# Mixture-of-experts stage with three tile sizes in mixed order, a reordered router, and one block for retention, experts and end

### Which function is being tuned?

```python
def _L0_ffn_ref(x, W1, b1, W2, b2, Wa, Wb):        # x: layer norm of (128, 32, 256); Wa: (8, 256, 1024), Wb: (8, 1024, 256)
    pooled = x.mean(axis=1)
    h = jnp.tanh(pooled @ W1 + b1)                 # W1: (256, 64)
    logits = h @ W2 + b2                           # W2: (64, 8)
    probs = softmax(logits)
    top_p, top_i = jax.lax.top_k(probs, 3)
    top_w = top_p / top_p.sum(axis=-1, keepdims=True)
    w = jnp.einsum('bk,bke->be', top_w, one_hot(top_i, 8))
    zone_outputs = jnp.zeros_like(x)
    for e in range(8):
        z = gelu(x @ Wa[e]) @ Wb[e]                # gelu in its tanh form
        zone_outputs = zone_outputs + z * w[:, e, None, None]
    return x + zone_outputs

x = x + _L0_xattn_ref(_layernorm(x), ctx, ...)
x = x + _L0_attn_ref(_layernorm(x), ...)           # retention
x = x + _L0_ffn_ref(_layernorm(x), ...)
```

### What does the change do?

- There are three kinds of tile: 16 batches (B, 19 of them), 8 (M, 9) and 4 (S, 8), in the order `S BBMBBMB` and seven times `BMBS`; 408 slots in all. B and M are split as before; S has buffers of its own and multiplies in plain fp32, once per product, without any splitting.
- The router compares logits instead of probabilities, places the slots by a scan over the three kinds, and writes two plans: a short one for the first S and the first B (20 slots), then the whole one. The slots' weights are worked out after the plans, and their matmuls stand on TensorE behind the first S. The load of a table for gelu stands at the router's end.
- The quarters of the weights are ordered 0, 2, 1, 3, and the first half of the hidden columns, not of the contraction, makes a quarter of the up matrix. The last high quarter of an M is made by ScalarE (before: by VectorE, for tiles of 8); ScalarE's last normalise moves behind the tanh.
- The seed of `acc` (the store from columns to `acc`) is issued after the weight loads of the first two tiles (before: in the middle stage).
- The tiles are written out one by one (before: loops over most of them). Where the kind changes between split and plain, the last two down products of the tile before stand together behind the second up product.
- The rows for the end are read back into the set of weights that the last split tile doesn't use. Middle, experts and end are functions in one block.

```diff
-UNIT, SLOTS = 8, 16
-UNITS = (TOP * B + E * (UNIT - 1)) // UNIT
-SMALL = 9
-BIG = (UNITS - SMALL) // 2
+KINDS = "BMS"
+SIZE = dict(B=16, M=8, S=4)
+ORDER = "S" + "BBMBBMB" + "BMBS" * 7
...
+        dve.wait_ge(lg_done, 1)
+        done(dve.tensor_copy(logits[:, :], psLg))
+        dve.tensor_tensor(above[:, :, 0, :], by_j(logits[:, :]), by_e(logits[:, :]), ALU.is_gt)
+        done(dve.tensor_tensor(above[:, :, 1, :], by_j(logits[:, :]), by_e(logits[:, :]), ALU.is_equal))
+        done(dve.tensor_tensor(above[:, :, 1, :], above[:, :, 1, :], lower[:, :, :], ALU.mult))
+        done(dve.reduce_sum(rank[:, :], above[:, :, :, :].rearrange("p e h j -> p e (h j)"), AX.X))
+        dve.tensor_scalar(picked[:, :], rank[:, :], float(TOP), None, ALU.is_lt).then_inc(picked_ready, 1)
...
+        done(dve.tensor_tensor_scan(out=flat(ends), data0=flat(m.region), data1=flat(parts), initial=0.0,
+                                    op0=ALU.max, op1=ALU.add))
...
+        dve.tensor_tensor(hot_first[:, :, :], slot_k[:, :].unsqueeze(2).to_broadcast([P, TOP, FIRST]),
+                          m.first_no[:, :].unsqueeze(1).to_broadcast([P, TOP, FIRST]), ALU.is_equal).then_inc(first_ready, 1)
+        for k in range(TOP):
+            dve.tensor_scalar(hot[k][:, :], slot_no[:, :], slot_k[:, k:k + 1], None, ALU.is_equal).then_inc(hot_ready, 1)
+            if k == 0:
+                dve.wait_ge(first_done, 1)
+                to_plan(m.plan_first, psFirst, FIRST)
...
+        return a[:, :, k * FF // 2:(k + 1) * FF // 2] if k < 2 else b[:, (k - 2) * FC // 2:(k - 1) * FC // 2, :]
...
+        for t in range(TILES):
+            load(t)
+            if t == 1:
+                route.parts["seed"](sp)
...
+        for w, t in enumerate(WIDE):
+            if w + 1 < len(WIDE):
+                set_free(pool, w + 1)
+                for k in PARTS[0:3]:
+                    lo_part(pool, w + 1, k)
+            if t + 1 < TILES and not is_wide(t + 1):
+                gather_own(t + 1)
+            if w + 2 < len(WIDE):
+                gather_wide(w + 2, size(WIDE[w + 2]))
...
+        def gelu_own(t, fc):
...
+            act.activation(own_h[fc % 4][:, :], psH[fc % 4][:, 0:NS], ACT.Gelu_apprx_tanh).then_inc(gelu_done, 1)
...
+            w = wide_of(t) + 1
+            for fc in range(FC):
+                gelu_wide(t, fc)
+                if w < len(WIDE) and fc == 2:
+                    high_x(w)
+                if w < len(WIDE) and 3 <= fc < 7:
+                    high_w(w, PARTS[fc - 3])
...
+                if fc == 2:
+                    begin_combine(t - 1)
+                if 2 <= fc < 2 + PIECES:
+                    combine(t - 1, v, fc - 2)
+                if fc == 4 and w < len(WIDE):
+                    low_x(w)
+                if fc == 7 and w < len(WIDE):
+                    lo_part(dve, w, PARTS[3])
...
+                for dc in range(DC):
+                    last = pe.matmul(out, own_a[:, dc, fc * P:(fc + 1) * P], cols_s[:, dc, :], start=(dc == 0),
+                                     stop=(dc == DC - 1))
+            last.then_inc(up_done, 1)
...
+        for t in range(TILES):
+            other = t > 0 and is_wide(t) != is_wide(t - 1)
+            for fc in range(FC):
+                up(t, fc)
+                if t > 0 and fc < 2 and not other:
+                    down(t - 1, FC - 2 + fc)
+                if t > 0 and fc == 1 and other:
+                    down(t - 1, FC - 2)
+                    down(t - 1, FC - 1)
+                    if t == 1:
+                        route.parts["slot_weights"](pe)
+                if fc >= 2:
+                    down(t, fc - 2)
```

More of the change, by code:

```diff
@@ L25, with fits, slot_of @@
 FC = FF // P
-UNIT, SLOTS = 8, 16
-UNITS = (TOP * B + E * (UNIT - 1)) // UNIT
-SMALL = 9
-BIG = (UNITS - SMALL) // 2
[L33 to L38, removed]
+KINDS = "BMS"
+SIZE = dict(B=16, M=8, S=4)
+ORDER = "S" + "BBMBBMB" + "BMBS" * 7
+NUM = {k: ORDER.count(k) for k in KINDS}
+BASE = dict(B=0, M=NUM["B"] * SIZE["B"], S=NUM["B"] * SIZE["B"] + NUM["M"] * SIZE["M"])
+NSLOT = sum(NUM[k] * SIZE[k] for k in KINDS)
+TILES = len(ORDER)
+NSTEP = B // SIZE["S"]
+WIDE = [t for t in range(TILES) if ORDER[t] != "S"]
+def fits():
+    for fours in range(TOP * B // 4, (TOP * B + 3 * E) // 4 + 1):
+        for ones in range(E + 1):
+            for twos in range(E + 1):
+                if (fours - ones - 2 * twos) % 4 == 0 and fours >= ones + 2 * twos:
+                    mids = twos + 2 * max(0, (fours - ones - 2 * twos) // 4 - NUM["B"])
+                    if ones + 2 * max(0, mids - NUM["M"]) > NUM["S"]:
+                        return False
+    return True
+assert fits()
+FIRST = SIZE["S"] + SIZE["B"]
 COLS = NG * P
-PAD = UNIT * T
+PAD = SIZE["S"] * T
+def slot_of(t):
+    return BASE[ORDER[t]] + SIZE[ORDER[t]] * ORDER[:t].count(ORDER[t])
 def wait_for(eng, sem, count):
@@ L552, in tables @@
     m.expert_no = new.sb("expert_no", [P, E])
-    m.steps = [new.sb(f"steps{n}", [P, NSTEP]) for n in range(2)]
+    m.step_no = new.sb("step_no", [P, NSTEP])
+    m.width, m.region = new.sb("width", [P, 3, E]), new.sb("region", [P, 3, E])
+    m.lens = new.sb("lens", [P, 4, E])
+    m.in_part = new.sb("in_part", [P, 4, E])
     m.router_loaded = new.sem("router_loaded")
@@ L588, in tables @@
+        done(pool.memset(m.region[:, :, :], 0.0))
+        for i, k in enumerate(KINDS):
+            pool.memset(m.region[:, i, 0:1], float(BASE[k]))
+        pool.memset(m.lens[:, 0, :], 0.0)
+        pool.memset(m.in_part[:, 0, :], 1.0)
+        pool.memset(m.in_part[:, 3, :], 0.0)
     m.load_router, m.build_tables = load, build
@@ L949, in experts, with on_pool, rstd @@
-def experts(nc, new, m, psum, wa, wb, x3_out):
+    def on_pool(pool):
+        pool.memset(pool_w[:, :, :], 0.0).then_inc(pads_made, 1)
+        pool.memset(xnT[:, :, 0:PAD], 0.0)
+        pool.memset(m.acc[:, :, 0:PAD], 0.0).then_inc(pads_made, 1)
+        def rstd(i):
+            pool.wait_ge(ag_done, i + 1)
+            wait_for(pool, rstd_done, i)
+            pool.tensor_scalar(var_eps[:, :], bn2_c[:, :, i, 1], EPS, None, ALU.add).then_inc(eps_added, 1)
+            pool.wait_ge(eps_added, i + 1)
+            pool.tensor_tensor(norm[:, i, 0, :], var_eps[:, :], m.minus_half4[:, :], ALU.pow).then_inc(rstd_done, 1)
+        for i in range(NCH):
+            if i not in ON_DVE:
+                pool.wait_ge(q_scaled, i + 1)
+                pool.tensor_tensor(x_c[:, :, i, :], x_c[:, :, i, :], q_c[:, :, i, :], ALU.add) \
+                    .then_inc(x3_by_pool, 1)
+            if i > 0:
+                rstd(i - 1)
+        rstd(NCH - 1)
@@ new lines, in slot_weights, with on_act, normalise, copy_turned @@
+    def slot_weights(pe):
+        for k in range(TOP):
+            pe.wait_ge(wide_ready, k + 1)
+            for h in range(2):
+                last = pe.matmul(psW, wide[k][h][:, :], hot[k][:, :], start=(k + h == 0), stop=(k + h == TOP))
+        last.then_inc(w_done, 1)
+    def on_act(act):
+        def normalise(i):
+            act.wait_ge(nmr_done, i + 1)
+            wait_x3(act, i)
+            for j in range(C):
+                act.activation(q_c[:, j, i, :], x_c[:, j, i, :], ACT.Identity,
+                               bias=norm[:, i, 1, j:j + 1], scale=norm[:, i, 0, j:j + 1]).then_inc(xn_done, 1)
+        def copy_turned(k):
+            act.wait_ge(xn_turned, k + 1)
+            i, h = k // 2, k % 2
+            act.activation(xnT_c[:, :, 2 * h:2 * h + 2, i, :],
+                           psX[k % 4][:, :].rearrange("p (c g n) -> p c g n", c=DC, g=2), ACT.Copy).then_inc(xn_copied, 1)
+        for i in range(NCH - 1):
+            normalise(i)
+            if i > 0:
+                for k in range(2 * i - 2, 2 * i if i < NCH - 2 else 2 * i - 1):
+                    copy_turned(k)
+        act.wait_ge(m.router_loaded, 64)
+        act.wait_ge(h_done, 1)
+        act.activation(hid[:, :], psH, ACT.Tanh, bias=b1_sb[:, :]).then_inc(hid_ready, 1)
+        copy_turned(2 * NCH - 5)
+        normalise(NCH - 1)
+        act.wait_ge(nmx_ready, 1)
+        act.activation(ex[:, :], logits[:, :], ACT.Exp, bias=nmx[:, :]).then_inc(ex_ready, 1)
+        for k in range(2 * NCH - 4, 2 * NCH):
+            copy_turned(k)
+        act.activation(spare[:, :], m.minus_half[:, :], ACT.Gelu_apprx_tanh)
@@ L957, in experts @@
+    return Stage(on_pool, on_sp, on_pe, on_act, on_dve, seed=seed, slot_weights=slot_weights, copy_weights=copy_weights)
+PIECES = SIZE["S"]
+def experts(nc, new, m, psum, wa, wb, x3_out, route):
     sb, sem = new.sb, new.sem
-    N = SLOTS * T
+    N = SIZE["B"] * T
+    NS = SIZE["S"] * T
+    pair = lambda name, shape, i: [sb(f"{name}{h}{i}", shape, F32R) for h in ("hi", "lo")]
+    own_a, own_b = sb("own_a", [P, DC, FF]), sb("own_b", [P, FC, D])
     raw_a, raw_b = sb("raw_a", [P, DC, FF]), sb("raw_b", [P, FC, D])
-    pair = lambda name, shape, n: [[sb(f"{name}{h}{i}", shape, F32R) for h in ("hi", "lo")] for i in range(n)]
@@ L961, in experts @@
```

(204 more changed lines are left out.)

780 lines of the change are left out of this document (302 added, 478 removed).

### What does the profiler show before the change?

One profiled execution on the slowest core, in us unless ns is written; L12 is line 12 of the kernel. 1 busy time (PEld: TensorE's weight loads), 2 busy tenths in 40 slices (PEclk: granted clock), 3 DMA queues, 4 the chain that ended last, 5 costly groups with the idle time before them and its releaser, 6 DMA issues. The chain is left out here.

```text
span 990.6 us, 20700 instructions
## 1 busy us (share of the span) xinstructions
PE 907.9 (92%) x5754; PEld 748.6 (76%) x5754; DVE 555.4 (56%) x1440; ACT 567.8 (57%) x1074; POOL 474.9 (48%) x765
## 2 busy tenths in 40 slices
PE   6799999999937299999999999999999999998895
PEld 4578777887614178888888888888888888888885
DVE  1466666666666634555555445555554555666665
ACT  4366655665418266666666556666655566566650
POOL 3122222222155075555666565566665656577740
PEclk9999999999958589999999999999999999999998
DMA  8755444554013843222333322223333222454556
GB/s 281 243 157 173 150 143 146 166 162 149 1 65 107 263 141 106 86 85 85 93 109 97 112 97 85 85 85 106 106 100 109 87 85 88 127 166 156 167 179 224
DMA packets 83336, 128.07 MB, mean 129 GB/s; under 512 B 3810, under 2 KB 58210, under 8 KB 83042
## 3 DMA queue, kind: packets, MB, share of 16 engines
q1 hardware_dynamic: 83298, 127.61, 40.5%
HBM read 115.02 MB, written 8.39 MB: 125 GB/s over the span
## 5 line engine op out<-in xcount | busy, mean ns | idle before, releaser
L1133 DVE TENSOR_TENSOR h_lo<-pair,h_hi 128x512 fp32r<-128x512 f32 (+1 forms) x256 | 153.0, 611 | 285.2 <-ACT pair L1104 151.7
L1103 ACT ACTIVATE h_hi<-pair 128x512 fp32r<-128x512 f32 (+1 forms) x256 | 137.6, 537 | 235.9 <-PE pair L1168 235.9
L1020 POOL TENSOR_TENSOR wa_lo<-raw_a,wa_hi 128x1024 fp32r<-128x1024 f32 x62 | 149.9, 2417 | 158.8 <-ACT wa_hi L1094 158.8
L1168 PE MATMUL pair<-x_hi,wa_hi 128*128 128x512 f32 (+1 forms) x512 | 185.2, 362 | 11.6 <-DVE x_lo L1149 11.6
L1181 PE MATMUL pair<-h_hi,wb_hi 128*128 128x512 f32 (+1 forms) x512 | 185.9, 363 | 10.8 <-DVE h_lo L1133 10.8
L1168 PE MATMUL pair<-x_lo,wa_hi 128*128 128x512 f32 (+1 forms) x512 | 184.9, 361 | 0.0
L1168 PE MATMUL pair<-x_hi,wa_lo 128*128 128x512 f32 (+1 forms) x512 | 184.8, 361 | 0.0
L1181 PE MATMUL pair<-h_lo,wb_hi 128*128 128x512 f32 (+1 forms) x512 | 184.0, 359 | 0.0
L1181 PE MATMUL pair<-h_hi,wb_lo 128*128 128x512 f32 (+1 forms) x512 | 183.9, 359 | 0.0
L1020 POOL TENSOR_TENSOR wb_lo<-raw_b,wb_hi 128x1024 fp32r<-128x1024 f32 x55 | 144.5, 2644 | 18.3 <-ACT wb_hi L1094 18.3
L1104 ACT ACTIVATE pair<-pair 128x512 f32<-128x512 f32 (+1 forms) x256 | 136.5, 533 | 0.0
(11 more groups left out here) (206 smaller groups left out, 1198.3 us busy)
## 6 DMA issues: line engine op xcount, KB each, us to landing
acc<-in_ctx_dram SPq DMA_DIRECT2D x32, 1024.0 KB
raw_a<-in_L_ffn_Wa_dram SPq DMA_DIRECT2D x64, 512.0 KB, 3.4
raw_b<-in_L_ffn_Wb_dram SPq DMA_DIRECT2D x64, 512.0 KB, 3.9
x_all<-in_x_dram SPq DMA_DIRECT2D x8, 512.0 KB, 6.6
xnT<-in_ctx_dram SPq DMA_DIRECT2D x32, 128.0 KB
out_dram<-x_all SPq DMA_DIRECT2D x8, 512.0 KB, 3.0
acc<-xnT SPq DMA_DIRECT2D x2, 2048.0 KB, 11.7
x_rest<-out_dram SPq DMA_DIRECT2D x1, 1536.0 KB, 11.1
```

The costliest lines, as they stand in the source:

```text
L1020: eng.tensor_tensor(part_of(k, wa_s[q][1], wb_s[q][1]), part_of(k, raw_a, raw_b), part_of(k, wa_s[q][0], wb_s[q][0]).bitcast(F32), ALU.sub ...
L1103: act.activation(h_s[fc % 4][0][:, 0:w], hidden, ACT.Gelu_apprx_tanh).then_inc(gelu_done[fc], 1)
L1133: dve.tensor_tensor(lo, psH[fc % 4][:, 0:w], hi.bitcast(F32), ALU.subtract).then_inc(h_lo[fc], 1)
L1168: last = pe.matmul(psH[fc % 4][:, 0:w], wa_s[r][a][:, dc, fc * P:(fc + 1) * P], x_s[r][b][:, dc, 0:w], start=(n == 0), stop=(n == 2 * len( ...
```

### How fast was the old version?

| | |
|---|---|
| median of 3 runs | 993.06 us (992.65 to 993.29) |
| the profiled execution: its time, its span | 992.3 us, 990.6 us |
| TensorE (PE) busy | 907.9 us, 92% of the span |
| VectorE (DVE), ScalarE (ACT), GpSimd (POOL) busy | 555.4, 567.8, 474.9 us |
| mean granted clock of TensorE | 0.964 |

### Did it help?

The edit saved 4.4% of the run time.

The changed kernel takes 948.93 us (948.15 to 950.02) beside 992.86 us for the kernel before: a ratio of 0.956, 95% interval [0.954, 0.958], 43.9 us less.

What follows compares the result with a forecast made beforehand. TensorE was taken to bound the experts, standing still in the router. From 993 us the forecast took 33 for the tiles, 4 for the mixed order, 3 for the earlier start and 1 for the end: 952 us, range 940 to 967.

Steps and rivals of the forecast that it cites:

- the sum of the tiles on TensorE: Experts: tiles of 16, 8 and 4 cost 590 us on TensorE in place of 623 us, 33 us less.
- first tile of 16 starts earlier: Router to experts: first plan some 6 us earlier, first big tile starts about 3 us sooner.
- seven tiles of 4 on the path: Experts: seven tiles of 4 add 54 us to TensorE's path.
- mixed order: Experts: a tile of 8 waits less at its sides, 0.5 us each, 4 us less in all.
- end: End stage: keeps its adds and stores, 1 us less.
- The price of a tile of 4: Experts: 64 plain-fp32 records about 0.12 us apart, so about 7.7 us a tile.
- 13.4 us for a tile of 8: Experts, kernel before: 96 matmuls at 20/143 us each, of which 13% is waiting.
- The strongest way to the other side: Experts: TensorE waits 1.5 us at 30 changes of tile size, giving 997 us; slower was given 0.05.

### Why was the prediction right?

**The main cause is the sum of the tiles on TensorE.** Four tiles of 16 went, at 21.76 us each, and seven tiles of 4 came onto the path at 7.18 us each: 87.0 us less and 50.3 us more, 36.7 of the 42.9 us by which the span shrank. That TensorE's stream sets the time, and no relief of other engines, was shown by changing the list alone (both lists leave out some pairs of batch and expert): six tiles of 4 made tiles of 8 brought the kernel from 948.93 to 983.76 us, 5.8 us each, the difference of the two tiles' costs; six tiles of 4 taken out brought it to 906.11 us, 7.1 us each. No run took away a tile of 16; its 21.76 us is the distance between two of them in both traces. The mechanism of the forecast, TensorE's one stream of matmuls with the prices read per record, was right.

| part | forecast, us | measured in the traces, us |
|---|---|---|
| first tile of 16 starts earlier | -3 | -5.0 |
| four tiles of 16 fewer | -87 | -87.0 |
| seven tiles of 4 on the path | +54 | +50.3 |
| nine tiles of 8 in mixed order, against the kernel before with its loops written out | -4 | +3.3 |
| loops written out | 0 | -5.1 |
| first tile of 16 (the slots' weights are multiplied inside it), 22.41 against 21.89 | 0 | +0.5 |
| end | -1 | -0.2 |
| sum (the span shrank by 42.9) | -41 | -43.2 |

**The price of a tile of 4 was nearly right.** The forecast took a plain-fp32 record over 128 columns to follow the next after 0.12 us, because its mean duration was that of a split matmul over 256 columns. The distance is 0.112 us, so 64 records make 7.18 us, not 7.7. Comparing mean durations gave the distance within 7%, though each mean is more than twice the distance. In these rows a mean exceeds its distance by the same 0.163 us (0.275 and 0.112 us, 0.283 and 0.120 us, 0.390 and 0.227 us over 512 columns), so records of equal duration follow each other at nearly equal distances. With the same tiles split into high and low parts the kernel took 1016.67 us: each needs 96 records at 0.11 us and costs 12.2 us at the full clock, and in five of the seven the granted clock fell to half.

The Trainium skill, "TensorE: Matmul & The Clock Gate", section "LDWEIGHTS (loading the stationary operand)", gives the time of a weight load as its columns divided by 1.2, in ns; by an estimate from it 107 ns for 128 columns. The distances of 0.11 us over 128 columns and 0.12 us over 256 agree with it as a lower bound, but no run here changed the columns of the weights, so that the load sets the distance is not shown.

**The step that failed is the mixed order.** The forecast had each tile of 8 gain 0.5 us from standing between tiles of 16, and named the splitting of the next big tile's weights as what could cost time there. Neither is so in that order. A tile of 8 costs 13.02 us in the changed kernel, 12.58 us in it when the nine stand together, and 12.65 us in the kernel before once its loops are written out. Against the last of these the nine cost 3.3 us more (9 x (13.02 - 12.65)); with the nine put together and nothing else changed the kernel took 944.34 us, 4.6 us less. In the mixed order the wait is VectorE's: at a tile's start it reads one register for each batch of the tile before, 16 behind a tile of 16, and is idle for 3.75 us ahead of the first low part of the hidden values. With those reads moved into the tile of 16 the kernel took 937.42 us and a tile of 8 11.88 us; the splitting was the same, and TensorE waited in none of them. Where the tiles of 8 stand together, splitting does cost time: 8 registers are read, VectorE isn't idle, but its part of the splitting takes 3.36 us (1.22 us in the mixed order), and TensorE waits 0.85 us behind it. Why it takes longer there no run shows.

The forecast's 13.4 us for a tile of 8 was too high as well, by 0.4 us: the window of 20 us from which it came held two waits in about one and a half tiles, while whole tiles took 12.87 and 13.27 us by turns. It stood on both sides of the sum and so did no harm.

**The term that was overlooked is the loops.** The tiles were written out, and the forecast counted nothing for it. The kernel before with its tiles written out, and nothing else changed, took 987.11 us, 5.3 us less. In the trace of before it shows in the distances, 21.76 and 22.04 us by turns between tiles of 16 and 12.87 and 13.27 us between tiles of 8 (written out 21.76 and 12.65 us), and in VectorE, which is idle for up to 5.47 us ahead of a tile's first low part, written out for 4.9 us in most tiles.

**The router gave more than was counted, but not all that it gained.** The first plan is written at 326.5 us, 8.9 us earlier than the plan before; the first tile of 16 starts only 5.0 us earlier, at 342.64 us. Two things end just ahead of it: the first tile of 4, which has been on TensorE since 331.5 us, and the low part of the first big tile's weights, at 342.29 us; those weights are loaded behind the weights of the tile of 4. So a faster tile of 4 alone would have gained little. The windows of the kernel after over these stretches (length, then busy us and records of TensorE, its weight loads, VectorE, ScalarE and GpSimd, then the granted clock) show TensorE at half of its full clock, 0.50 and 0.64, for most of that tile:

```profile
331.00:336.00 5.00, 2.92 (x13) 2.66 (x13) 1.22 (x9) 1.29 (x4) 1.48 (x8) 0.50 1.04 361
336.00:341.00 5.00, 5.00 (x29) 5.00 (x30) 1.02 (x1) 1.74 (x6) 0.00 (x0) 0.64 1.11 383
341.00:346.00 5.00, 5.00 (x34) 4.51 (x34) 3.64 (x2) 3.37 (x7) 3.78 (x2) 1.00 1.02 426
```

This 5.0 us is read from the traces alone; no run took the router apart, so the shares of the shorter chain, the earlier logits and the missing block boundary stay open.

**The strongest way to the other side did not happen.** It had TensorE wait 1.5 us at every change of size, 45 us in all. From the first tile of 16 to the last matmul of the experts TensorE waits 10.6 us, in ten places: the first down products of the nine tiles of 8 and of the first tile of 16.

That the sum came out only 3 us off is partly luck: the mixed order was credited with 4 us and cost 3, and the loops gave 5 that were not counted, so these two misses nearly cancel. What is left is mostly the cheaper tile of 4 (4 us) and the earlier start (2 us).

### What carries over to other kernels?

When one engine's stream sets the time, price each kind of tile by the distance between its records and add up; here that gave both changes in the number of tiles within 1 us, but it missed a change of the order alone by 4.6 us, because the price of a tile of 8 depends on its neighbours. A small tile is cheap only if it has few matmuls: below 256 columns a split matmul hardly got cheaper (0.111 us over 128 columns, 0.120 us over 256), so one plain-fp32 product over 128 columns (two records) beat three split ones. When an engine sits idle ahead of an instruction whose named releaser has long been done, look for register reads in its program, and move them to where that engine has time.

### What did the runs show of the hardware?

- Reading 16 column offsets into registers left VectorE idle for 3.75 us ahead of its next instruction, and none of it counts as busy. From the start of the instruction in front it was 4.96 us with 16 registers and 2.53 us with 8: by an estimate from these, 0.30 us a register, in part beside that instruction.
- A loop of two tiles cost 0.28 us a round between tiles of 16, although TensorE's matmuls follow one another without any wait in the profile: VectorE was idle for 5.47 us ahead of its first low part (4.9 us in most tiles when written out), and TensorE's next product started 0.14 us behind that part's end.
- In a stream of split matmuls over 128 columns the granted clock fell in five of seven tiles, to 0.74 over a window of 22 us in which TensorE was busy for 20.62 us. At half of the full clock, 1.2 instead of 2.4 GHz, the distance was 0.213 us against 0.11. The plain-fp32 tiles of the same width kept 1.00 from the second one on.
